# Scores and row maxima of a causal attention as four 32-column matmuls each

**Profile.** One profiled execution on the slowest core, in us unless ns is written; L12 is line 12 of the kernel. 1 busy time (PEld: TensorE's weight loads), 2 busy tenths in 40 slices (PEclk: granted clock), 3 DMA queues, 4 the chain that ended last, 5 costly groups with the idle time before them and its releaser, 6 DMA issues. The chain is left out here.

```text
span 2582.1 us, 45077 instructions
## 1 busy us (share of the span) xinstructions
PE 2427.4 (94%) x13088; PEld 982.8 (38%) x13088; DVE 1676.8 (65%) x3382; ACT 1400.1 (54%) x2950; POOL 423.0 (16%) x836
## 2 busy tenths in 40 slices
PE   7995599999999999999999999999999899999999
PEld 4552133333333333333333333333333255656566
DVE  5775588888878888788888788888887011111111
ACT  4441066676766766666676676767767721111110
POOL 5550411010111101011110111101111140303000
PEclk9996599999999999999999999999999999999999
DMA  6999902240413405043140422404000121222210
GB/s 213 295 292 222 140 22 35 44 72 7 73 26 54 71 6 74 10 68 50 30 74 5 73 29 51 72 6 73 6 8 9 43 93 66 82 65 65 65 65 32
DMA packets 135325, 179.78 MB, mean 70 GB/s; under 512 B 14450, under 2 KB 115204, under 8 KB 133060
## 3 DMA queue, kind: packets, MB, share of 16 engines
q1 hardware_dynamic: 132356, 171.91, 31.0%
q0 software_dynamic: 1248, 4.28, 0.5%
q10 hardware_dynamic: 1504, 0.92, 0.1%
HBM read 108.77 MB, written 68.16 MB: 69 GB/s over the span
## 5 line engine op out<-in xcount | busy, mean ns | idle before, releaser
L710 ACT ACTIVATE pr<-sc 128x512 f32<-128x512 f32 (+3 forms) x2560 | 1175.2, 538 | 606.5 <-PE sc L750 602.5
L822 DVE CUSTOM_DVE_ANT_0 ring<-ring,mask 128x640 f32<-128x640 f32 (+7 forms) x1024 | 901.4, 908 | 143.9 <-PE ring L732 129.0
L732 PE MATMUL ring<-ks,qs 96*128 96x512 bf16 (+3 forms) x2752 | 722.9, 347 | 62.5 <-DVE mx L822 25.6
L750 PE MATMUL sc<-qs,ks 99*128 99x512 bf16 (+3 forms) x2560 | 735.2, 354 | 31.3 <-ACT pr L710 13.3
L766 PE MATMUL pv<-pr,vq 128*32 128x512 f32 (+3 forms) x5120 | 604.7, 545 | 14.0 <-POOL pr L683 14.0
L820 DVE TENSOR_REDUCE mx<-ring 128x1 f32<-128x896 f32 (+4 forms) x512 | 489.2, 956 | 122.5 <-PE ring L732 114.6
L683 POOL TENSOR_SCALAR_AFFINE_SELECT pr<-pr 128x256 f32<-128x256 f32 x512 | 209.0, 408 | 1525.2 <-ACT pr L710 1520.3
L750 PEld LDWEIGHTS sc<-qs,ks 99*128 99x128 bf16 x2560 | 212.6, 98 | 586.1 <-ACT pr L710 436.5
L732 PEld LDWEIGHTS ring<-ks,qs 96*128 96x128 bf16 x2752 | 224.4, 99 | 465.3 <-DVE mx L822 185.0
L1031 DVE TENSOR_TENSOR y<-ps_y,x_res 128x256 f32<-128x256 f32 x64 | 27.2, 425 | 440.7 <-PE ps_y L986 440.7
L948 ACT ACTIVATE g<-ps_h,b1c 128x512 f32<-128x512 f32 x128 | 88.0, 687 | 391.4 <-PE ps_h L965 391.4
(11 more groups left out here) (64 smaller groups left out, 857.3 us busy)
## 6 DMA issues: line engine op xcount, KB each, us to landing
qk_scr<-parts SPq DMA_DIRECT2D x64, 384.0 KB, 4.8
qs<-qk_scr SPq DMA_DIRECT2D x96, 256.0 KB, 8.8
ks<-qk_scr SPq DMA_DIRECT2D x96, 256.0 KB, 19.1
v_scr<-vp SPq DMA_DIRECT2D x64, 256.0 KB, 4.6
vq<-v_scr SPq DMA_DIRECT2D x16, 1024.0 KB, 25.5
x_in<-in_x SPq DMA_DIRECT2D x16, 512.0 KB, 4.9
xnT_scr<-xnT SPq DMA_DIRECT2D x16, 512.0 KB, 2.8
zn_scr<-zn SPq DMA_DIRECT2D x64, 128.0 KB, 1.8
```

The lines of the kernel that those rows point to most:

```text
L710: nc.scalar.activation(pr[h // 2][s % 2][:, h % 2, q0:], sc[bank(u, s, h)][:, q0:], ACT.Exp).then_inc(exp_done, 1)
L732: ins = pe.matmul(pair[:, at + k1:at + k1 + w], qs[of][0:KROWS, h, t * P:(t + 1) * P], ks[of][0:KROWS, h, k0 + k1:k0 + k1 + w], start=True ...
L750: pe.matmul(sc[bank(u, s, h)][:, q0:], ks[u][:, h, j * P:(j + 1) * P], qs[u][:, h, c * CH + q0:(c + 1) * CH], start=True, stop=True).then_ ...
L822: ins = nc.vector.tensor_tensor_reduce(out=piece, in0=piece, in1=mask[:, MW - keys:MW], scale=1.0, scalar=NEG, op0=ALU.add, op1=ALU.max, a ...
```

**Timings so far.**

- time, median of 3 runs: 2579.66 us (2575.39 to 2581.11)
- span of the profiled execution: 2582.1 us
- TensorE matmuls busy: 2427.4 us (94%)
- VectorE busy: 1676.8 us (65%)
- ScalarE busy: 1400.1 us (54%)
- idle of TensorE before ring matmuls (released mostly by VectorE) / scores / value products: 62.5 / 31.3 / 14.0 us
- matmul instructions: ring maxima (L732) / scores (L750) / value products (L766): 2752 / 2560 / 5120
- of the ring maxima from 700 to 1500 us, of width 512 / 384 / 256 / 128: 725 / 169 / 168 / 180
- of the scores from 700 to 1500 us, of width 512 / 384 / 256 / 128: 809 / 112 / 116 / 116
- starts of the first of two 128-wide scores, and of the matmul behind them: 709.30, 709.42 us

**Task.**

```python
# x: (4, 2048, 256) float32, 16 heads of 16, LayerNorm first (xn), all float32
Q, K, V = (xn @ W + b).reshape(b, s, h, dh).transpose(0, 2, 1, 3)      # three projections
scores = einsum('bhqd,bhkd->bhqk', Q, K) / sqrt(dh)
scores = where(causal, scores, -100000.0)
A = softmax(scores, axis=-1)
Z = einsum('bhqk,bhkd->bhqd', A, V)
out = einsum('bhsd,de->bse', Z, WO) + h * bO        # DH = 16, summed over the heads
x = x + out + ffn(xn)                               # 1,024 hidden units, exact gelu,
                                                    # weights W1, W2 plus outer products of 16 tokens, per batch
```

**Patch.** Each matmul of a ring maximum and each matmul of a score becomes four: the stationary operand is cut into four pieces of 32 columns, and each piece writes 32 partitions of the same PSUM tile, with the same moving operand. The signal to the next engine is sent by the last of the four. Value products, transposes and the other stages stay as they are.

```diff
+COLS = P // 4
...
                             for k1 in range(0, keys, CH):
                                 w = min(CH, keys - k1)
-                                ins = pe.matmul(pair[:, at + k1:at + k1 + w], qs[of][0:KROWS, h, t * P:(t + 1) * P],
-                                                ks[of][0:KROWS, h, k0 + k1:k0 + k1 + w], start=True, stop=True)
+                                for q in range(0, P, COLS):
+                                    ins = pe.matmul(pair[q:q + COLS, at + k1:at + k1 + w], qs[of][0:KROWS, h, t * P + q:t * P + q + COLS],
+                                                    ks[of][0:KROWS, h, k0 + k1:k0 + k1 + w], start=True, stop=True)
                         ins.then_inc(ring_ready, 1)
...
-                    pe.matmul(sc[bank(u, s, h)][:, q0:], ks[u][:, h, j * P:(j + 1) * P], qs[u][:, h, c * CH + q0:(c + 1) * CH],
-                              start=True, stop=True).then_inc(sc_ready, 1)
+                    for k in range(0, P, COLS):
+
+                        ins = pe.matmul(sc[bank(u, s, h)][k:k + COLS, q0:], ks[u][:, h, j * P + k:j * P + k + COLS], qs[u][:, h, c * CH + q0:(c + 1) * CH],
+                                        start=True, stop=True)
+                    ins.then_inc(sc_ready, 1)
```

**Forecast.** TensorE was taken to bound attention, busy 486 of 500 us. From 2580 us, 150 gained at geometry switches, 30 lost on 128-wide matmuls and 30 in new waits gave 2490 us, range 2425 to 2625.

**Outcome.** Run time went up by 1.9%.

The changed kernel takes 2625.95 us (2622.22 to 2633.1) where the kernel before takes 2578.86 us in the same comparison: 1.0193 times as long, 95% interval 1.0172 to 1.0214. It is slower by 47 us. That lies 1 us above the upper end of the predicted range and on the other side of the kernel before than the 2490 us forecast.

What follows compares the result with a forecast made beforehand.

Steps and rivals of the forecast that it cites:

- TensorE bounds attention, VectorE next, at about 90% afterwards: Attention: TensorE busy 486 of 500 us sets the time; VectorE, 417 us or 83%, would rise to about 90%.
- Leaving and entering the value products' geometry costs about 0.145 and 0.1 us a step: Around value products on TensorE: switches cost about 0.24 us in each of 640 steps; removing them gains 150 us.
- 30 us of new waits: Attention: VectorE, with a ring of only two buffers, gives back perhaps 30 us.
- Four load-and-matmul pairs cost 0.11 us, so 128-wide matmuls lose 30 us: Split matmuls: hidden behind 512, 384 and 256 columns; some 650 of 128 lose 0.05 us each, 30 us.
- The bound of 27 to 45 ns a pair: Value products: eight pairs in 0.36 us, so at most 45 ns each, about 27 if the switch is idle time.
- The sum for all that: Whole kernel: 150 us gained, 30 lost at 128 columns, 30 in new waits, from 2580 to 2490 us.
- The way to slower: Split matmuls: sustained 60 ns a pair makes all 5,312 take 1,275 us, not about 930; near 2770 us; slower overall 0.27.
- The step that failed: TensorE in attention: some 16,000 added matmuls and as many weight loads, priced at 27 to 45 ns a pair.

**Why the prediction was wrong.**

The main cause of the slower time is that TensorE ran out of instructions. Cutting every score and row-maximum matmul in four more than doubled TensorE's code, from 109 packets of 16 KB to 233, and each group's burst of loads of queries, keys and values (4 MB) held up the packets that bring it: behind each of 13 bursts TensorE stood still for 4.1 to 7.4 us, and it ran at 1.2 in place of 2.4 GHz for a while behind it. With the change kept and only those loads spread over 32 steps the kernel took 2486.1 us in place of 2626.0, so these stops and what follows them cost 140 us. The gain of the tiles was real but smaller: with spread loads, the kernel before takes 2580.2 us and the changed one 2486.1, 94 us less. The difference of the two, 46 us, is the loss, since spreading the loads alone leaves the kernel before where it was (2580.2 for 2579.1 us).

Point by point:

- **TensorE bounds attention, VectorE next, at about 90% afterwards.** Right once the stops are gone. In the changed kernel with its loads spread TensorE is busy 763 of 800 us and VectorE 699, 87%.
- **Leaving and entering the value products' geometry costs about 0.145 and 0.1 us a step.** Right as a mechanism. A set of value products of 384 columns went from 0.79 to 0.65 us, and with only the row maxima in tiles the cost came up at the new borders (0.31 us from a full-width score of 512 columns to a tile, 0.22 to a full-width product). The size of the sum was too large: the steps that gained did so by about 0.22 us rather than 0.24, and about a third of the 40 steps of a group gained little or nothing. The medians of all steps add up to 107.9 us a group before and 102.5 in the changed kernel with its loads spread, 87 us in 16 groups, for the 150 that were put in. The prediction had set 30 us of new waits against that; TensorE's idle time before its three attention groups grew by 19 us (107.8 to 126.9). In ten of the twelve steps that gained nothing this idle time grew, by 0.06 to 0.26 us in the median, and VectorE or ScalarE ended it. So these two engines most likely set those ten steps; for the other two the cause is open.
- **Four load-and-matmul pairs cost 0.11 us, so 128-wide matmuls lose 30 us.** Wrong in the price. In the timeline of the changed kernel with its loads spread,

```profile
735.18 0.28 PE L767 MATMUL sc<-qs,ks 99*32 99x128 bf16 x8
735.29 0.55 PE L747 MATMUL ring<-ks,qs 96*32 96x512 bf16 x8
```

  two heads of 128-wide scores, eight matmuls with their eight weight loads, take 0.11 us, or 55 ns for four pairs, the same as one wide matmul before. The bound of 27 to 45 ns a pair had been read from float32 value products. These most likely were held up by their own data and not by the number of instructions: four of 384 columns take 0.32 us in the changed kernel, and four bf16 ones of that width 0.16. The loss is nil.
- **The sum for all that, -150 + 30 + 30 = -90 us**, met the gain of 94 us with spread loads, but by errors that cancel: 87 us and not 150 gained in the steps, new waits contained in that, and no loss at 128 columns.
- **The way to slower: a sustained pace of 60 ns a pair, 2770 us.** The wrong mechanism. In steady stream four pairs at 128 columns take 55 ns, 14 ns a pair; what failed is their supply, and not all the time but mostly for 4 to 7 us once a group, while the DMA engines are full. That the measured time came out slower is no success of this rival.
- **The step that failed** is "Added are some 16,000 matmuls and as many weight loads": they were priced on TensorE alone. Their 2 MB of additional code, and the transfers that it competes with, had no term in the sum. In place of nothing they cost 140 us. The page of the kernel before had the rows for it, the busy share of the DMA engines in 40 slices of 65 us and the instruction queue:

```profile
DMA  6999902240413405043140422404000121222210
...
q8 instruction: 109, 1.79, 0.3%
```

  The share reaches 0.4 of a slice in attention because it stands at 1.0 for some 27 us in each group.

Of the 140 us about 98 are idle time in stops (106.5 us, against 8.8 with the loads spread). The other 42 go with the clock: from the first value product to the last TensorE works for 99 us at 1.2 GHz in the changed kernel and for 12 with the loads spread, and these 87 us more at half the rate are worth at most 43. The Trainium skill ("TensorE: Matmul & The Clock Gate", section "Part 1: The HAM clock gate") has the clock fall to half when the engine idles; the trace agrees, with a granted clock of 0.66 in the 5 us of a stop and in the 5 us behind it, from 1.00 ahead of it.

The contrary explanation that the narrow tiles themselves stop the engine is excluded: a kernel with full-width matmuls cut along their moving columns, to nearly the same number of instructions, took 2705.3 us with the burst and 2592.8 without.

Not tried: moving the code packets ahead of the loads. The late packet itself took 1.9 us, against a median of 1.1 for all, so nearly all of its delay lies ahead of its recorded start. Whether it was asked for late or stood in a queue behind the loads is open.

**What to carry to other kernels.**

A change that multiplies the instructions of an engine has a second price, the DMA traffic that fetches them: take the time between the instruction queue's packets, and look for stretches in which bulk loads fill the DMA engines for longer than one or two of these times. Here the engines were full for 27 us at a time: at one packet per 17 us TensorE went through it, at one per 11 us and less it stopped. It ran on for 12 to 15 us after its last packet in the changed kernel, one and a half to two packets' worth. Idle time "issue" in the middle of a job, on an engine that has no wait there, with all others stopping behind it, is how it looks, and the cure that worked here is to spread the bulk loads over the steps rather than to take the change back. A switch between a narrow-tile and a full-width geometry cost about 0.1 us each way, so such work should be changed as a whole. Over the 28 steps of a group that no stop disturbs, the medians add up to 78.8 us in the kernel before, 74.9 with scores and row maxima in tiles, and 79.8 with the row maxima alone in tiles.

**What the hardware showed that was not expected.**

- Four bf16 matmuls of 32 columns each, with four weight loads of 32 columns, take the time of one matmul of 128 columns with one load: about 55 ns at 128 moving columns, 108 at 256, 162 at 384, 219 at 512, in steady stream of row maxima, the same in the kernel before and in the changed one with its loads spread.
- Full-width matmuls of 512 columns cut into four of 128, with the same weights loaded again for each, cost only 0.02 to 0.03 us per step.
- A burst of 4 MB was harmless at one 16 KB code packet per 17 us, cost stops of up to 3.7 us at one per 11 us, and long stops of 4 to 7 us behind it at one per 8 us.
